# Attention with distances: the transposes of the exponentials follow two turns behind the scores

### What is the reference?

```python
qkv = x @ W_qkv
q, k, v = jnp.split(qkv, 3, axis=-1)
q, k, v = (heads(q), heads(k), heads(v))
dots = jnp.einsum('bhid,bhjd->bhij', q, k) * SCALE
dist = jnp.clip(seq[:, None] - seq[None, :], -MAX_POS, MAX_POS) + MAX_POS
rel = rel_table[dist]
pos_attn = jnp.einsum('bhnd,nrd->bhnr', q, rel) * SCALE
dots = dots + pos_attn
attn = jax.nn.softmax(dots.astype(jnp.float32), axis=-1).astype(q.dtype)
out = jnp.einsum('bhij,bhjd->bhid', attn, v)
return out.transpose(0, 2, 1, 3).reshape(b, n, HEADS * DIM_HEAD) @ W_out + b_out
```

### Which lines change?

Three edits, of which the first two belong together.

1. The lags of back and of everything behind it grow by one turn on PE, ACT and DVE: back(s - 2), values at s - 3 and s - 4, pick at s - 5 and s - 6, and so on. scores(s), distances_out(s), top(s) and exp(s) stay. The loops run one turn longer.
2. `E` has three buffers, taken in turn by `s % 3`. The third is the first 1024 columns of `shared`, which is free at that time because of the third edit. exp(s) waits for the transposes of turn s - 3 where it waited for those of turn s - 2.
3. The pack `l3a` is sent for at the beginning of the sweeps, by the function that waits for it there, and no longer at the beginning of L1's attention.

```diff
-        E = sb("r_e", [P, 2, PIX])
+        EE = sb("r_e", [P, 2, PIX])
+        E = (EE[:, 0], EE[:, 1], SPARE)
...
-                    ins = pe.transpose(PS[:, 4 + h, j * P:(j + 1) * P], E[:, t % 2, c:c + P], W["ident"])
+                    ins = pe.transpose(PS[:, 4 + h, j * P:(j + 1) * P], E[s % 3][:, c:c + P], W["ident"])
...
-        for s in range(ALL + 5):
+        for s in range(ALL + 6):
             if s < ALL:
                 scores(s)
             else:
                 pe.wait_ge(sem("exp"), 2 * ALL)
                 keep_clock()
-            if 0 <= s - 1 < ALL:
-                back(s - 1)
-            if last(s - 2):
-                values(s - 2, 0)
+            if 0 <= s - 2 < ALL:
+                back(s - 2)
             if last(s - 3):
-                values(s - 3, 1)
+                values(s - 3, 0)
             if last(s - 4):
-                pick(s - 4, 0)
+                values(s - 4, 1)
             if last(s - 5):
-                pick(s - 5, 1)
+                pick(s - 5, 0)
+            if last(s - 6):
+                pick(s - 6, 1)
...
-            if s >= 2:
-                act.wait_ge(sem("backs"), 2 * s - 2)
+            if s >= 3:
+                act.wait_ge(sem("backs"), 2 * s - 4)
             for a in range(2):
-                act.activation(E[:, t % 2, a * CH:(a + 1) * CH], PS[:, 2 * (t % 2) + a], ACT.Exp,
+                act.activation(E[s % 3][:, a * CH:(a + 1) * CH], PS[:, 2 * (t % 2) + a], ACT.Exp,
...
-            if last(s - 4):
-                group_out(s - 4)
+            if last(s - 5):
+                group_out(s - 5)
             if s + FIRST < ALL:
                 distances_out(s)
-            if 0 <= s - 1 < ALL:
-                back_out(s - 1)
+            if 0 <= s - 2 < ALL:
+                back_out(s - 2)
...
-            if 0 <= s - 2 < ALL:
-                back_out(s - 2)
-            if last(s - 6):
-                outputs(s - 6)
+            if 0 <= s - 3 < ALL:
+                back_out(s - 3)
+            if last(s - 7):
+                outputs(s - 7)
...
-            def send_l3a(sp):
-                send(sp, "l3a", shared)
+            def l2a_ready(sp):
                 sp.wait_ge(arrived["l2a"], 16)
...
         def l3a_ready(sp):
+            send(sp, "l3a", shared)
             sp.wait_ge(arrived["l3a"], 16)
...
-        l2_attention(nc, XN, PS, W, scratch, l2f_ready)
+        l2_attention(nc, XN, PS, W, scratch, shared[:, 0:PIX], l2f_ready)
```

More of the change, by code:

```diff
@@ L1286, in l2a_pack, with l2_attention @@
     return p
-def l2_attention(nc, XN, PS, W, scratch, loads):
+def l2_attention(nc, XN, PS, W, scratch, SPARE, loads):
     with ExitStack() as ctx:
@@ L1634, in outputs @@
                               bc(rden[:, b, g], 2, DH), ALU.mult).then_inc(sem("o_out"), 1)
-        for s in range(ALL + 7):
-            if 0 <= s - 2 < ALL:
-                back_out(s - 2)
-            if last(s - 6):
-                outputs(s - 6)
+        for s in range(ALL + 8):
+            if 0 <= s - 3 < ALL:
+                back_out(s - 3)
+            if last(s - 7):
+                outputs(s - 7)
             if s < ALL:
@@ L2792, in send_l1_l2 @@
                 sp.wait_ge(arrived["l1"], 16)
-            def send_l3a(sp):
-                send(sp, "l3a", shared)
+            def l2a_ready(sp):
                 sp.wait_ge(arrived["l2a"], 16)
             l0_mlp(nc, X, PS, pack("mlp", shared), send_l1_l2)
-            l1_attention(nc, X, PS, pack("l1", tile), send_l3a)
+            l1_attention(nc, X, PS, pack("l1", tile), l2a_ready)
         XN = sb("normed", [P, T])
```

### What does the profiler show before the change?

How to read it: one execution, slowest core, us unless ns; L and a number is a source line. 1 busy time by engine, 2 the same in 40 slices (tenths; PEclk the granted TensorE clock), 3 DMA queues, 4 the chain that set the end, 5 groups by cost and what they waited for, 6 DMA issues and landing times. The chain is left out here.

```text
span 1582.0 us, 29789 instructions
## 1 busy us (share of the span) xinstructions
PE 1446.2 (91%) x12304; PEld 711.5 (45%) x12304; DVE 976.6 (62%) x1464; ACT 865.5 (55%) x1294; POOL 303.0 (19%) x122
## 2 busy tenths in 40 slices
PE   7798999899888998999999999899999999858888
PEld 4222222122435756666666666554444444326433
DVE  6789889888724546777777777224443333558443
ACT  6578777777543445777777776223333333241351
POOL 3667666766000001100110110000000000020010
PEclk9999999999999997999999999999999999989999
DMA  2000000000020005335434431000000000000000
GB/s 76 1 2 2 2 2 2 2 2 2 1 87 17 1 1 186 140 141 187 151 144 173 180 147 48 1 0 0 1 1 0 0 0 1 31 2 3 2 1 27
DMA packets 21094, 70.01 MB, mean 44 GB/s; under 512 B 736, under 2 KB 17248, under 8 KB 18528
## 3 DMA queue, kind: packets, MB, share of 16 engines
q1 hardware_dynamic: 20672, 67.06, 11.5%
q10 hardware_dynamic: 288, 1.05, 0.2%
HBM read 33.50 MB, written 34.60 MB: 43 GB/s over the span
## 5 line engine op out<-in xcount | busy, mean ns | idle before, releaser
L255 POOL TENSOR_TENSOR l_work<-l_a_scores,l_work 128x2048 f32<-128x2048 f32 x63 | 231.4, 3674 | 107.0 <-PE banks L688 107.0
L1573 ACT ACTIVATE r_e<-banks,r_max 128x512 f32<-128x512 f32 x256 | 162.1, 685 | 51.1 <-DVE r_max L1614 51.1
L636 DVE TENSOR_TENSOR l_work<-banks,sc_negc 128x1024 f32<-128x1024 f32 x128 | 156.1, 1220 | 40.9 <-PE banks L735 25.1
L688 PE MATMUL banks<-l_work,pack_l 32*32 32x512 f32 x4096 | 158.3, 599 | 23.8 <-ACT l_work L607 20.0
L607 ACT ACTIVATE l_work<-banks,pack_l 128x1024 f32<-128x1024 f32 x128 | 142.6, 1114 | 61.8 <-PE banks L688 60.7
L1608 DVE TENSOR_REDUCE r_raw<-banks 128x1 f32<-128x640 f32 (+1 forms) x128 | 109.8, 858 | 90.9 <-PE banks L1492 89.1
L1512 PE MATMUL banks<-pack_l2a,r_e 128*128 128x128 f32 x1024 | 148.1, 286 | 8.8 <-ACT r_e L1573 8.6
L1492 PE MATMUL banks<-r_k,r_q 32*128 32x128 f32 (+3 forms) x832 | 149.1, 467 | 1.3 <-DVE r_v L1436 1.3
L263 DVE TENSOR_TENSOR l_work<-banks,l_a_scores 128x2048 f32<-128x2048 f32 x64 | 145.9, 2280 | 0.0
L601 ACT ACTIVATE l_work<-l_work 128x1024 f32<-128x1024 f32 x126 | 132.4, 1052 | 9.8 <-POOL l_work L255 9.8
L1512 PEld LDWEIGHTS banks<-pack_l2a,r_e 128*128 128x128 f32 x1024 | 112.9, 143 | 53.1 <-ACT r_e L1573 44.5
(11 more groups left out here) (439 smaller groups left out, 2256.1 us busy)
## 6 DMA issues: line engine op xcount, KB each, us to landing
distances<-r_rd SPq DMA_DIRECT2D x16, 2048.0 KB, 6.3
r_band<-distances SPq DMA_DIRECT2D x16, 1536.0 KB, 7.1
pack_l2f_l3f<-pack_dram_l2f SPq DMA_DIRECT2D x1, 2244.5 KB, 9.5
pack_l2f_l3f<-pack_dram_l3f SPq DMA_DIRECT2D x1, 1248.5 KB, 6.1
pack_l<-pack_dram_l SPq DMA_DIRECT2D x1, 1231.0 KB, 5.5
residual<-x ACTq DMA_DIRECT2D x2, 512.0 KB, 4.8
out<-residual SPq DMA_DIRECT2D x4, 256.0 KB, 2.0
pack_l2a<-pack_dram_l2a SPq DMA_DIRECT2D x1, 715.0 KB, 4.5
```

The costliest lines, as they stand in the source:

```text
L255: return pool.tensor_tensor(image(H1R[:, (c + 1) % 3]), bc(A[:, n, 8 * i:8 * i + 4], 2, 16), bc(b, 3, HW), ALU.add)
L636: dve.tensor_tensor(image(H2M[:, (2 * c + part) % 3]), image(PS[:, MAX + j:MAX + j + 2]), bc(NEGC[:, j:j + 2, n, i, rows(half)], 3, HW), A ...
L688: ins = pe.matmul(PS[32 * u:32 * u + 32, bank], w2(j), h[32 * j:32 * j + 32, u], start=True, stop=True, tile_position=(32 * j, 32 * u))
L1573: act.activation(E[:, t % 2, a * CH:(a + 1) * CH], PS[:, 2 * (t % 2) + a], ACT.Exp, bias=mx[:, t % 2:t % 2 + 1], scale=-1.0).then_inc(sem( ...
```

### How fast was the old version?

| | us |
|---|---|
| median of 3 runs | 1587.91 |
| lowest, highest | 1584.73, 1593.19 |
| the profiled execution, its own time | 1583.83 |
| its span in the profile | 1582.0 |
| heads stage: first scores to last matmul | 614.6 to 999 |
| PE busy over the span | 1446.2 (91%) |
| DVE, ACT, POOL busy | 976.6, 865.5, 303.0 |
| granted TensorE clock, mean | 0.978 |

### What happened to the run time?

New time over old: 0.9876, so faster.

The changed kernel takes 1569.77 us (median of 11 runs, 1564.33 to 1580.34), the kernel before 1588.62 (11 runs beside them, 1584.73 to 1596.73). The ratio is 0.9876, 95% interval 0.9851 to 0.9900: 1.2% faster, 18.9 us by the medians. The forecast was 1574 us and 0.9% on a median of 1587.91.

What follows compares the result with a forecast made beforehand. PE was taken as the bound, in a round of waits with DVE and ACT. Terms -15.0 + 0.6 + 1.5 - 0.6 + 0.5 = -13.0 us gave 1570.8 against the profile, 1574 us on the median's level; range 1566 to 1583.

Steps and rivals of the forecast that it cites:

- PE and the round of waits: In the heads, PE, DVE and ACT wait for one another each turn; 0.99 us in 23.07 lost per eight turns.
- Steady turns: Sweep over the heads: eight turns take 22.08 us without waits; over about 121 turns, -15.0 us.
- The picture of the wait: PE's transposes wait for exponentials by 0.60, 0.22, 0.10 and 0.07 us in eight turns; the lag ends each wait.
- What is late next: With two turns of lag in the heads, no other wait comes last and PE alone sets the pace.
- The three rings: Heads, new order: scores to exponential to next but one scores, DVE's bank copy, ACT's copies; 0.78, 0.6, 0.2 us spare.
- Three buffers: Exponentials in the heads: a third buffer costs nothing, is worth nothing alone, but is needed with two turns of lag.
- The beginning: First turns of the heads: scores(2) waits for all of exp(0), +0.6 us; 1.2 GHz lasts longer, +1.5, bounds 0 to +4.
- The end: Behind the heads' last scores: more work covers the last exponential, -0.6 us; one more unused matmul, +0.5.
- The pack l3a: Transfer of 625.5 KB moved to the sweeps, where SP waits for PE: zero cost; 3.6 us without that cover.
- The rivals: Half the gain, another wait (1582, chance 0.10); no gain, PE full (1590, 0.06); slower, the clock (1598, 0.05).
- The one with the clock: Heads' beginning: 1.2 GHz lasts on or falls again; held over 20 turns, +23 or more, 1598 us; chance 0.05.

Runs made afterwards that it cites:

- the pick put first: The kernel before with the second part of the pick moved ahead of the transposes on PE; 1589.06 us, ratio 0.9989.
- the lag alone: The kernel before with the longer lags only, two buffers of exponentials and l3a sent for early; 1568.13 us, ratio 0.9877.
- the change once more: The changed kernel run again unaltered, for a second profile; 1574.16 us, ratio 0.9894.
- The two kernels without values: The kernel before and the changed kernel, each without values, group copy, pick and outputs; 1523.68 and 1475.73 us, one run each.
- both fillings: The changed kernel with unused matmuls in PE's two idle times at the beginning of the heads, one and two; 1572.39 us, ratio 0.9895.
- all four kernels with a filling and the old end: Unused matmuls in PE's idle times at the heads' beginning: changed kernel with both 1572.39 us, first only 1582.67, second only 1570.28; kernel before with both 1587.41.
- the last kernel: The kernel before with the lag alone, both fillings, and an end matmul waiting for the last exponential but one; 1563.68 us, ratio 0.9828.

### Why was the prediction right, and where it was not?

- **PE and the round of waits bound the stage: right.** PE went from 293.02 to 300.00 busy of 300. Reading start times gave 0.99 us in eight turns; measured 23.07 - 22.10 = 0.97. Busy time gave 7 of 300, that is 0.54 in eight turns, too little. The Trainium skill (Perfetto Trace Analysis, Identifying the Most-Contended Engine) says that matmul busy time is no good measure of how near PE is to its peak, because matmuls are pipelined. The trace agrees: 7 us less of idle time came with 12.6 us saved in 300.
- **Steady turns: right in kind and size.** -15.0 forecast, -14.4 measured; the difference is one turn fewer in the table (0.1) and 0.96 us saved in eight turns, not 0.99 (0.4).
- **The picture of the wait: right in the sum, loose in kind.** I counted gaps, each filled by the lag. They are one missing distance that moves when work is moved (the pick put first: nothing gained). For the change both give the same number; for the edit of the pick they differ by 10 us.
- **"What is late next": nothing, right.** The three rings had 0.78, 0.6 and 0.2 us to spare by my working, and no turn is longer than its kind. A third turn of lag changes no steady turn.
- **Three buffers: wrong.** Needed, I wrote; two do. It did not touch the time.
- **The beginning: the step that failed.** My terms were +0.6 for idle time and +1.5 for the clock, bounds 0 to +4. Measured: the clock -3.8 in the profiled pair (about -3 over all profiles), and beginning and end together without the clock -1.3, where I had +0.5 (0.6 - 0.6 + 0.5). Two parts. First, I took the turns there as PE's own work, because at 0.50 they are; as soon as the clock is up they are the turns in which the lag saves most. Second, I let the clock wait for the first values, since it had risen within a microsecond of them. It did so in all three profiles with a lag of one that have values and a fall there: 20.5, 20.5 and 17.1 us at 0.50, ended 0.9 to 1.3 us behind the start of the first values. With a lag of two or three it rose before them every time: 6.8, 10.2, 10.2 and 13.7 us at 0.50, ended 11.6 to 15.8 us behind the first scores. And with a lag of one and no values at all it rose too, after 23.9 us. I had taken the rule of the Trainium skill that transposes don't count for the clock as matmuls do (TensorE: Matmul & The Clock Gate, Part 4: PE-mode transpose) to mean that it would stay down until the values. The trace does not bear that out: it rose amid scores and transposes, and stayed at 1.00 in a kernel that has nothing else. What the page says of transposes by themselves is not tested by that, since scores, which are matmuls, stand beside them in every run.
- **The end.** The idle time fell as forecast (1.60 to 0.96), the unused matmul came as forecast, and a low clock that cost the kernel before 1.3 us was absent. I had no term for it. It seems to come with the order: such a fall ahead of the last pick is in three of the four profiles at a lag of one with values (last pieces of 11.80, 11.81 and 11.94 us, 10.50 in the fourth), and in none of the eight with a longer lag.
- **The pack l3a: right,** hidden.
- **The rivals.** None came. The one with the clock was right to look at the beginning and wrong in sign: the low clock got shorter, not longer.

The sums side by side: forecast -15.0 (steady) + 0.5 (beginning and end) + 1.5 (clock) = -13.0; measured for the stage -14.4 (steady) - 1.3 (beginning and end) - 3.8 (clock at the beginning) - 1.3 (clock at the end) = -20.8. The sign of the clock term is what parts them most.

A slip in my own sum: 1570.8 + 4.1 is 1575 us and not 1574, so that -13.0 was -0.8% and not -0.9%.

And some luck. The measured 1569.77 lies in the range of 1566 to 1583, but the bounds of my terms alone (15.5 saved, nothing lost at the beginning) reach down to 1572 only; the rest is the room that I had left for scatter. In the profiled pair I had beginning and end, clock included, 8.4 us too dear (+2.0 forecast, -6.4 measured). The part without the clock was right: with span times (1 - granted clock) taken off each run, an estimate that takes off too much where waits hide a low clock, the medians of the lag alone and of the change once more are 12.1 and 14.3 us below those of before on the same chip, and the forecast without its clock term was -14.5.

**Left open.** Why a lag of one keeps the clock low until the values and a lag of two does not. In both, PE does the same kinds of work by turns there. It is not where the fall begins: both kinds of beginning, near 2 and near 4.6 us behind the first scores, are found with either lag. It is not idle time either that the profile shows, since PE is busy throughout those turns in both orders. The two kernels without values add 23.9 us at a lag of one and 3.4 at a lag of two, so four profiles (17.1 us and more) stand against five (13.7 and less); I take it as an effect of the order, but no experiment here isolates its cause. Open too: what makes the clock fall at the end of the stage in some executions and not in others. The scatter of 16 us between runs of one kernel is in large part clock: of the eleven runs of the change, the four slowest are the four with the lowest granted clock, 0.969 to 0.971.

### What carries over to other kernels?

In a hand-ordered pipeline, measure from start to start the distance that one unit of work needs between two of its steps, and compare it with what the bounding engine has to do between them in its shortest turn. If that is less, add a turn of lag; moving other work into the gap only hands the wait to the next turn. Count when within the turn a buffer is really released before giving it a third copy, and read the first turns of a stage on their own: they are shorter than the steady ones, and the clock is often still low in them.

### What the hardware did that I had not expected

- The clock fell behind two idle times of only 1.1 and 1.9 us with dense work between them, and for 3.4 us with either of them filled; one and two unused matmuls of 512 columns in them kept it at 1.00. The idle time of 1.6 us in the projections ahead was followed by no fall in thirteen profiles.
- Holding it up there paid in the stage, and not in the whole time of the changed kernel (0.9895 with both fillings, 0.9894 without): in all four kernels with a filling and the old end (one profile each) the clock was at 0.50 for 10 to 24 us behind the stage. But so it was in two without any filling (the third turn of lag, and the second profile of the change, 13.7 us), and not in the last kernel, which has both fillings. I can't say that the filling causes it.
- PE at 1.00 with matmuls of 32 rows and transposes alone: 99.87 us busy of 100, eight turns in 16.83 us.
